# Cross-attention of a Perceiver layer: swapped value product with row sums in a PSUM bank, and that product ahead of the score tile in each slot

**Profile.** How to read it: one execution, slowest core, us unless ns; L and a number is a source line. 1 busy time by engine, 2 the same in 40 slices (tenths; PEclk the granted TensorE clock), 3 DMA queues, 4 the chain that set the end, 5 groups by cost and what they waited for, 6 DMA issues and landing times.

```text
span 889.6 us, 16567 instructions
## 1 busy us (share of the span) xinstructions
PE 817.8 (92%) x5746; PEld 705.1 (79%) x5746; DVE 494.6 (56%) x913; ACT 594.4 (67%) x976; POOL 524.0 (59%) x373
## 2 busy tenths in 40 slices
PE   5899999999999999999999999999999787777875
PEld 2668888888888888888888888898888785675663
DVE  5335554654555555545554555556545785576653
ACT  3367777777777876777676767777776775546633
POOL 3267767667786868586667776777675761201100
PEclk9799999999999999999999999999999899999977
DMA  7122313222222223132303131313132210000000
GB/s 242 53 71 76 101 48 101 74 75 75 74 74 74 75 73 97 50 104 67 116 32 121 50 97 50 98 50 100 48 98 98 94 58 1 2 1 12 13 13 13
DMA packets 51233, 61.57 MB, mean 69 GB/s; under 512 B 6896, under 2 KB 37888, under 8 KB 51200
## 3 DMA queue, kind: packets, MB, share of 16 engines
q1 hardware_dynamic: 51200, 61.13, 22.6%
HBM read 60.07 MB, written 1.05 MB: 69 GB/s over the span
## 4 chain that ended last, share of the span: by engine, by line
PE 80%; DVE 11%; ACT 4%; issue 4%; POOL 2%; DMA 0%; DVEq 0%; POOLq 0%; ACTq 0%
PE low L1238 32%; PE high L1277 29%; PE low L1225 2%; PE low L1297 2%; PE high L1365 2%; PE high L1460 2%; PE low L1288 2%; DVE prob L852 1%; PE low L1405 1%; DVE nmax_a L1047 1%; PE low L1254 1%; PE low L1488 1%; PE low L1433 1%; POOL pt_lo L464 1%; PE high L1520 1%
## 5 line engine op out<-in xcount | busy, mean ns | idle before, releaser
L464 POOL TENSOR_TENSOR pt_lo<-prob,pt_hi 128x512 fp32r<-128x512 f32 (+1 forms) x202 | 263.0, 1302 | 185.6 <-ACT pt_hi L603 185.2
L1277 PE MATMUL high<-cn_hi,pt_hi 128*128 128x258 f32 (+1 forms) x832 | 243.0, 292 | 5.7 <-POOL pt_lo L464 2.4
L839 DVE TENSOR_TENSOR top<-low,top 128x512 f32<-128x512 f32 (+1 forms) x176 | 121.6, 691 | 208.5 <-ACT prob L591 208.2
L1277 PE MATMUL high<-cn_lo,pt_hi 128*128 128x256 f32 (+1 forms) x832 | 235.6, 283 | 0.0
L1277 PE MATMUL high<-cn_hi,pt_lo 128*128 128x258 f32 (+1 forms) x832 | 235.5, 283 | 0.0
L591 ACT ACTIVATE prob<-low 128x512 f32<-128x512 f32 x192 | 114.7, 597 | 144.8 <-PE low L1238 139.6
L1277 PEld LDWEIGHTS high<-cn_hi,pt_hi 128*128 128x128 f32 (+1 forms) x832 | 158.5, 191 | 17.9 <-issue 4.3
L1277 PEld LDWEIGHTS high<-cn_hi,pt_lo 128*128 128x128 f32 (+1 forms) x832 | 158.8, 191 | 4.7
L1277 PEld LDWEIGHTS high<-cn_lo,pt_hi 128*128 128x128 f32 (+1 forms) x832 | 158.9, 191 | 0.0
L852 DVE TENSOR_TENSOR prob<-prob,low 128x512 f32<-128x512 f32 (+1 forms) x208 | 140.6, 677 | 2.3 <-PE low L1254 2.3
L603 ACT ACTIVATE pt_hi<-prob 128x512 fp32r<-128x512 f32 (+1 forms) x208 | 131.6, 633 | 14.1 <-PE high L1277 5.3
(11 more groups left out here) (189 smaller groups left out, 997.0 us busy)
## 6 DMA issues: line engine op xcount, KB each, us to landing
raw_t<-in_ctx_t SPq DMA_DIRECT2D x48, 512.0 KB, 3.6
raw_n<-in_ctx_nat SPq DMA_DIRECT2D x48, 512.0 KB, 3.8
raw_t<-in_ctx_t SPq DMA_DIRECT2D x16, 65.0 KB, 1.9
raw_n<-in_ctx_nat SPq DMA_DIRECT2D x16, 65.0 KB
xs<-in_x SPq DMA_DIRECT2D x2, 512.0 KB, 3.9
prob<-in_w_gate SPq DMA_DIRECT2D x1, 1024.0 KB, 5.0
prob<-in_w_up SPq DMA_DIRECT2D x1, 1024.0 KB, 6.0
prob<-in_w_down SPq DMA_DIRECT2D x1, 1024.0 KB, 5.3
```

Of the source, the lines that this page charges most:

```text
L464: pool.tensor_tensor(pt_lo[0:n, at, :], prob[0:n, par, t, :], pt_hi[0:n, at, :].bitcast(F32), ALU.subtract).then_inc(pt_lo_ok, 1)
L839: dve.tensor_tensor(top[0:n, :], from_[0:n, :], prob[0:n, par, 0, :] if u == 1 else top[0:n, :], ALU.max).then_inc(bank_free, 1)
L1277: last = pe.matmul(acc_ps[j][:, 0:w], p_t[0:n, h, j * P:(j + 1) * P], c_n[0:n, t, 0:w], start=(t == 0 and i == 0), stop=(t == NT - 1 and i ...
```

**Old kernel.**

| | before |
|---|---|
| measured, median of 3 runs (range) | 890.53 us (890.0 to 893.4) |
| the profiled execution: time, span | 891.34 us, 889.6 us |
| TensorE: matmuls, share of the span | 817.8 us, 92% |
| VectorE | 494.6 us, 56% |
| ScalarE | 594.4 us, 67% |
| GpSimd | 524.0 us, 59% |
| chain that ended last, by engine | PE 80%, DVE 11%, ACT 4% |
| from 360 to 460 us: PE, DVE, ACT, POOL busy | 98.84, 54.83, 73.44, 70.48 us |

**Reference program.**

```python
q = (x @ Wq).reshape(b, n, HEADS, DIM_HEAD).transpose(0, 2, 1, 3)   # x: layernorm, (16, 64, 256)
k = (context @ Wk)...      # context: (16, 1601, 256)
v = (context @ Wv)...
scores = jnp.einsum('bhnd,bhmd->bhnm', q, k) * scale
attn = jax.nn.softmax(scores, axis=-1)
out = jnp.einsum('bhnm,bhmd->bhnd', attn, v)
out = out.transpose(0, 2, 1, 3).reshape(b, n, HIDDEN)
return out @ Wo + bo
```

**Patch.** The context becomes the stationary operand of `pv` and the probabilities the moving one, so that the accumulators come out transposed, two banks for each parity of the batch; `turn_acc` and the normalising of accumulators are gone. VectorE adds the probability tiles of a batch in a PSUM bank (`add_p`). That sum is split in two, and `sums` multiplies it with blocks of ones to sum over the partitions and to spread the result. `invert` takes the reciprocal, and `take_heads` multiplies by it when it takes the head outputs. In each slot but two of the even batches, and but those of the first batch, `pv` stands ahead of the score tile. In the last batch GpSimd makes all remainders, where VectorE made every second one before.

```diff
 # TensorE
-                parts = ((pt_hi, cn_hi, DA), (pt_lo, cn_hi, DA), (pt_hi, cn_lo, D))
-                for j in range(NJ):
...
-                    for i, (p_t, c_n, w) in enumerate(parts):
-                        last = pe.matmul(acc_ps[j][:, 0:w], p_t[0:n, h, j * P:(j + 1) * P], c_n[0:n, t, 0:w],
...
+                pe.wait_ge(pt_lo_ok, b * NT + (t + 1))
+                if t == 0 and more_than_one(b):
+                    pe.wait_ge(acc_lo_ok, (b - 1) * KD)
+                for k in range(KD):
+                    for i, (c_n, p_t) in enumerate(((cn_hi, pt_hi), (cn_hi, pt_lo), (cn_lo, pt_hi))):
+                        last = pe.matmul(acc_ps[2 * par + k][:, :], c_n[0:n, t, k * P:(k + 1) * P], p_t[0:n, h, :],
                                          start=(t == 0 and i == 0), stop=(t == NT - 1 and i == 2), skip_group_check=True)
                 last.then_inc(pv_ok, 1)
 
-            def turn_acc(b, par, k, o):
...
+            def sums(b, par, o):
+
+                pe.wait_ge(sum_lo_ok, b + 1)
+                pe.wait_ge(sides_ok, 1)
+                for i, s in enumerate((sum_hi, sum_lo)):
+                    for h in range(2):
+                        last = pe.matmul(o[:, 0:NJ * S], sides[:, h * DH:h * DH + P],
+                                         s[:, par, :].rearrange("p (j h r) -> p h j r", j=NJ, h=2)[:, h],
+                                         start=(i == 0 and h == 0), stop=(i == 1 and h == 1), skip_group_check=True)
+                last.then_inc(sums_ok, 1)
...
                     here = pieces(par, t, more, last)
-                    late = par == 0 and t == 11
-                    if late:
+                    first = not starts(b) and not (par == 0 and t in (9, 10))
+                    if first:
                         pv(b, par, t)
...
-                    if t in (1, 2) and not starts(b):
-                        if t == 2:
-                            pe.wait_ge(acc_lo_ok, b * KD - 1)
-                        turn_acc(b - 1, 1 - par, t - 1, move_ps)
...
+                    if t == 2 and not starts(b):
+                        pe.wait_ge(acc_lo_ok, b * KD - 1)
+                        sums(b - 1, 1 - par, acc_ps[2 - 2 * par])
...
-                    if not late:
+                    if not first:
                         pv(b, par, t)
 # VectorE
-            def normalise(b, par):
...
+            def add_p(b, par, t):
+                n = cols(t)
+                dve.wait_ge(exp_ok, b * NT + (t + 1))
+                if t > 1:
+                    dve.wait_ge(added, b * NA + (t - 1))
+                elif not starts(b):
+                    dve.wait_ge(sum_lo_ok, b)
+                dve.tensor_tensor(p_sum[0:n, :], prob[0:n, par, 0, :] if t == 1 else p_sum[0:n, :], prob[0:n, par, t, :],
+                                  ALU.add).then_inc(added, 1)
+
+            def split_sum(b, par):
+                dve.wait_ge(sum_hi_ok, b + 1)
+                dve.tensor_tensor(sum_lo[:, par, :], p_sum[:, :], sum_hi[:, par, :].bitcast(F32), ALU.subtract
+                                  ).then_inc(sum_lo_ok, 1)
+
+            def invert(b, par, from_):
+                dve.wait_ge(sums_ok, b + 1)
+                dve.reciprocal(rinv[:, :, par, :], from_[:, 0:NJ * S].rearrange("p (j r) -> p j r", j=NJ)
+                               ).then_inc(rinv_ok, 1)
...
+                    if t < NT - 1:
+                        add_p(b, par, t + 1)
```

More of the change, by code:

```diff
@@ L39, in perceiver_layer @@
     NG = len(GR)
-    DA = D + 2
     AH, AD = 16, D // 16
@@ L77, in perceiver_layer @@
         ct_lo = sb("ct_lo", [P, KD, MP], F32R)
-        cn_hi = sb("cn_hi", [P, NT, DA], F32R)
-        cn_lo = sb("cn_lo", [P, NT, DA], F32R)
+        cn_hi = sb("cn_hi", [P, NT, D], F32R)
+        cn_lo = sb("cn_lo", [P, NT, D], F32R)
         qp_hi = sb("qp_hi", [P, 2, KD, NQ], F32R)
@@ L87, in perceiver_layer @@
         prob = sb("prob", [P, 2, NT, NQ])
-        acc_n = prob[:, :, NT - 2:NT, :].rearrange("p a t q -> p a (t q)").rearrange("p a (j d) -> p a j d", j=NJ)
+        sum_hi, sum_lo = (t[:, :, KD - 1, :] for t in (acc_hi, acc_lo))
+        p_sum = move_ps
         pt_hi = sb("pt_hi", [P, 4, NQ], F32R)
@@ L92, in perceiver_layer @@
         row_top = sb("row_top", [P, NJ])
-        rinv = sb("rinv", [P, 2, NJ])
+        rinv = sb("rinv", [P, NJ, 2, S])
         stats = sb("stats", [P, RT, 6])
@@ L123, in perceiver_layer @@
         bias_k2 = sb("bias_k2", [P, KD, 2])
-        ones = sb("ones", [P, P])
+        sides = sb("sides", [P, 2 * P], F32R)
+        ones = sides[:, P:2 * P].bitcast(F32)
         w_abs = sb("w_abs", [P, 3, 2])
@@ L238, in perceiver_layer @@
         pt_lo_ok = sem("pt_lo_ok")
-        pt_lo_odd_ok = sem("pt_lo_odd_ok")
         pv_ok = sem("pv_ok")
-        acc_ok = sem("acc_ok")
+        added = sem("added")
+        sum_hi_ok = sem("sum_hi_ok")
+        sum_lo_ok = sem("sum_lo_ok")
+        sums_ok = sem("sums_ok")
         rinv_ok = sem("rinv_ok")
-        acc_n_act = sem("acc_n_act")
-        acc_n_dve = sem("acc_n_dve")
-        acc_turned = sem("acc_turned")
         acc_hi_ok = sem("acc_hi_ok")
@@ L270, in perceiver_layer @@
         masks_ok = sem("masks_ok")
+        sides_ok = sem("sides_ok")
         causal_ok = sem("causal_ok")
@@ L294, in starts, with more_than_one @@
             return isinstance(b, int) and b == 0
-        def last_batch(b):
-            return isinstance(b, int) and b == NB - 1
+        def more_than_one(b):
+            return not (isinstance(b, int) and b < 2)
         NF = 2 * KD
+        NA = NT - 1
         LEAD = 4
@@ L325, in perceiver_layer @@
         y_first = [ps[0], None, ps[1], None]
-        last_pair = [b[:, :].rearrange("p (j b r) -> p j b r", j=2, b=2) for b in acc_ps[2:4]]
-        move_pair = move_ps[:, :].rearrange("p (j b r) -> p j b r", j=2, b=2)
+        last_pair = [b[:, :].rearrange("p (j b r) -> p j b r", j=2, b=2) for b in acc_ps[0:2]]
+        loop_pair = [b[:, :].rearrange("p (j b r) -> p j b r", j=2, b=2) for b in (acc_ps[3], acc_ps[2])]
         block = ctx.enter_context(nc.Block())
@@ L420, in _ @@
             sp.wait_ge(pv_ok, (NB - 2) * NT + 4)
+            sp.wait_ge(added, (NB - 2) * NA + 3)
             load_ffn(0, "w_gate")
@@ L423, in _ @@
             sp.wait_ge(pv_ok, (NB - 2) * NT + 8)
+            sp.wait_ge(added, (NB - 2) * NA + 7)
             load_ffn(1, "w_up")
             batch(NB - 1, False, False)
-            sp.wait_ge(acc_turned, (NB - 1) * KD)
+            sp.wait_ge(sums_ok, NB - 1)
             load_ffn(2, "w_down")
@@ L441, in _ @@
             pool.memset(nhalf[:, :], -0.5).then_inc(pads_ok, 1)
-            pool.memset(cn_hi[:, :, D:D + 1].bitcast(F32), 1.0).then_inc(pads_ok, 1)
-            pool.memset(cn_hi[:, :, D + 1:DA].bitcast(F32), 0.0).then_inc(pads_ok, 1)
             pool.wait_ge(ident_ok, 1)
@@ L457, in split_n @@
                 pool.wait_ge(n_hi_ok, b * NG + g + 1)
-                pool.tensor_tensor(cn_lo[0:n, lo:hi, 0:D], raw_n[0:n, g % 2, 0:hi - lo, :],
-                                   cn_hi[0:n, lo:hi, 0:D].bitcast(F32), ALU.subtract).then_inc(n_lo_ok, 1)
+                pool.tensor_tensor(cn_lo[0:n, lo:hi, :], raw_n[0:n, g % 2, 0:hi - lo, :],
+                                   cn_hi[0:n, lo:hi, :].bitcast(F32), ALU.subtract).then_inc(n_lo_ok, 1)
             def split_p(b, par, t):
@@ L474, in batch @@
                 for t in range(NT):
-                    if t < NT - 1 and (more_n or t % 2 == 1):
+                    if t < NT - 1:
                         split_p(b, par, t + 1)
@@ L498, in _ @@
             pool.memset(own[:, :], 1.0).then_inc(masks_ok, 1)
-            pool.memset(ones[:, :], 1.0).then_inc(masks_ok, 1)
+            pool.memset(sides[:, :].bitcast(F32), 1.0).then_inc(masks_ok, 1)
             pool.wait_ge(masks_ok, 3)
+            pool.memset(sides[:, DH:P].bitcast(F32), 0.0).then_inc(sides_ok, 1)
             pool.affine_select(out=causal2[:, :, :], in_=causal2[:, :, :], compare_op=ALU.is_ge, fill=MASKED,
@@ L584, in split_n @@
                 act.wait_ge(ld_n[g % 2], (b * 2 + (g // 2 + 1)) * 16)
-                act.activation(cn_hi[0:n, lo:hi, 0:D], raw_n[0:n, g % 2, 0:hi - lo, :], ACT.Copy).then_inc(n_hi_ok, 1)
+                act.activation(cn_hi[0:n, lo:hi, :], raw_n[0:n, g % 2, 0:hi - lo, :], ACT.Copy).then_inc(n_hi_ok, 1)
             def take_scores(b, par, u, from_):
@@ L608, in split_qp, with split_acc @@
                                from_[:, :].rearrange("p (j b r) -> p j b r", j=NJ, b=2), ACT.Copy).then_inc(qp_hi_ok, 1)
-            def normalise(b, par):
[L611 to L618, removed]
+            def split_sum(b, par):
+                act.wait_ge(added, b * NA + NA)
+                act.activation(sum_hi[:, par, :], p_sum[:, :], ACT.Copy).then_inc(sum_hi_ok, 1)
+            def split_acc(b, par, k):
+                act.wait_ge(pv_ok, b * NT + NT)
+                if k == KD - 1:
+                    act.wait_ge(sums_ok, b + 1)
```

(100 more changed lines are left out.)

**Predicted.** The prediction took TensorE to bound the cross-attention loop, busy 98 to 99% of nearly every stretch. Its terms summed as 890.5 - 13 + 41 + 8 = 926 us, range 900 to 950.

**Effect.** The kernel now needs 9.7% more time.

The changed kernel takes 979.01 us (median of 4 runs, 976.97 to 982.67) against 891.96 us: a ratio of 1.0975, 95% interval 1.0919 to 1.1031. It is slower by 87 us, where 36 were forecast.

A forecast was written before the change was run, and what follows sets the result against it.

The forecast's parts named there:

- 13 us saved on TensorE: Cross-attention loop: dropping the accumulators' transposes saves about 16 us of issue and 4 of waits, sums add about 7; net 13 us.
- 41 lost because the remainders of the probabilities come late: Plain slots: one slot of 2.82 us against a 3.42 us chain loses 0.30 us a slot, 17 x 8 x 0.30 = 41 us.
- 8 lost on a longer wait for the maxima: Odd batches: the spread of the maxima loses the product hiding row maximum and shift, about 1 us for each of eight.
- The argument that VectorE's additions fit beside the other passes: VectorE in the loop: twelve additions a batch, about 0.68 us each, fit beside a slot's other two passes.
- the 4 us of waits beside the transposes: TensorE at the accumulators' transposes: some 4 us of waits beside them go away with the change.
- the sums, priced at 7 us: TensorE: four added products of 256 columns a batch, 0.12 us for 256 columns, about 7 us in all.
- The rival named in the prediction: Loop: ScalarE and GpSimd have the split ready in time, only 13 us saved, 877 us; chance of faster 0.08.

**Why the prediction was wrong.**

The forecast was a sum: 13 us saved on TensorE, 41 lost because the remainders of the probabilities come late, and 8 lost on a longer wait for the maxima. The direction and the mechanism named were right. What failed were the size of what the order costs, a term that was left out, and the gain.

**The main cause, named rightly and, with what hangs on it, sized too low.** The forecast was that the product ahead of the score leaves ScalarE and GpSimd one slot too few to make the remainder of the probabilities, 0.30 us a slot and 41 us in all. The new order of product and score is the largest part of the loss. With only the order put back, the kernel takes 920.6 us instead of 979.0; with the order kept and the split of the next query's input moved back, 956.2; and with both put back 891.1. So the order costs 58 to 65 us of the 87.

In the run at 956.2 the product waits for the remainder 49 times in the loop, 25.9 us in records; with both put back it never waits for it there. With the 0.17 us that each record hides (0.71 lost where 0.54 is shown), that is an estimate of 34 us, not far from the forecast of 41: the waits were fewer than forecast (49, where 17 slots in each of eight pairs, two slots to a wait, make 68) and longer (0.71 us for 0.60). With ScalarE's order in a slot turned round, the wait over loop and what follows fell from 30.8 us to 4.7, so the chain through ScalarE's program order is the right one. No run took this wait alone away; its share of the order's cost is read from the waits and not measured by itself.

**What the order costs beside that was priced too low.** The forecast gave 8 us for the spread of the maxima in odd batches, the transposes that hand each row's maximum out. Against the run with both put back, that wait is 6.6 us longer (13.3 for 6.7). But the turn of the maxima in even batches, the transposes ahead of the row maximum, also lost the product that hid ScalarE's copy and VectorE's maximum behind the last score: 9.7 us more (12.9 for 3.2), not in the sum. And TensorE's busy time is 25 us longer (830.5 for 805.1): an estimate of 8 us of that is the hidden part of the waits above, some 5 are first products after a wait (0.50 us for 0.40), and the rest is put down to the clock that falls behind the waits, which no run measured apart. These terms with the remainder's recorded 25 us (30.8 for 5.8) are 67 us, measured 65.

**A term that was left out: the split of the next query's input, one slot later.** The diff moved it from slot 6 to slot 7 and the prediction passed over it. There its second half meets a 2.54 us GpSimd subtraction and takes 2.73 us instead of 0.69. The maximum that TensorE needs next stands behind it on VectorE. TensorE idles 4.21 us in each of six even batches; in five of them it comes back at half clock, and in the sixth the clock falls 1.1 us later. Moving that split alone back to slot 6 gains 23 us with the product ahead; with the product behind, both edits together are 29.5 us better than the order alone.

The Trainium skill, SBUF — State Buffer, section "SBUF: two separate sides", says that VectorE instructions with two SBUF inputs and GpSimd instructions that read SBUF share one pair of ports by an exclusive lock, so that the later one blocks for the whole of the other. The trace agrees: the second half of the split ended 0.55 us after the subtraction it met, and took 0.69 us where GpSimd was free.

**The argument that VectorE's additions fit beside the other passes** held as a count: with both put back, seven pairs of batches in the loop take 589.6 us for 598.1 before. It overlooked that VectorE works in program order too, so what matters is what stands ahead of the one maximum that TensorE waits for.

**The gain was put at 13 us and none arrived.** With the swapped product and the sums alone the kernel takes 891.05 us, a ratio of 0.999 (0.9972 to 1.0007). The loop does gain: those seven pairs take 8.5 us less. But the first turn of the maxima comes 3.1 us later (96.19 for 93.08), and at the last turn the kernel is 5.4 us ahead (685.75 for 691.18). What follows the loop loses those; why was not settled. Of the 13 us, the 4 us of waits beside the transposes stand in no row of the kernel before (TensorE's idle time ahead of them is 0.0), and the sums, priced at 7 us, also wait 4.9 us for their operand.

So the 53 us between forecast and result are 16 on the order (65 for 49), 23 on the late split and 13 on the gain, 52 us. The rival named in the prediction, that ScalarE and GpSimd run far enough ahead to have the remainder ready, is refuted by the 27.1 us for which the changed kernel waits for it.

**What to carry to other kernels.**

Turning round two pieces of one engine's slot keeps its work but shortens the loop through the others: follow each engine's program order around that loop, and compare it with the slots that lie between, for the rare consumers (here the maxima, once a batch) as well as for the regular one. Price also each small instruction that a diff moves, by what it stands in front of and which other engine is busy at that moment. Covering a wait at the place where it shows helps little when another engine's order sets it: the product put back behind the score in two slots of a pair gained about 6 us, put back everywhere 65.

**What the runs showed of the hardware.**

- TensorE's granted clock was 1.00 before the idle time of 4.21 us, 0.50 for some 8 us behind it, and 1.00 again; those are 2.4 and 1.2 GHz. It fell to 0.50 too behind waits of 2.84 us, and in some pairs but not in others behind one of 1.57. In the run with the product back in two slots, a stretch of some 10 us at 0.50 made a pair 3.3 us longer (95.6 us for 92.2 to 92.4). The Trainium skill, TensorE: Matmul & The Clock Gate, section "What's actually happening", says that the clock is gated between just these two levels by how busy TensorE has been; the trace agrees.
- A VectorE subtraction with two SBUF inputs (128x512) took 0.69 us with GpSimd free and 2.73 us when it started behind a 2.54 us GpSimd subtraction. A rounding copy of the same size took 0.43 us with GpSimd free, and 0.90 to 2.53 us in slots where GpSimd was working.
- A VectorE reciprocal of 128x256 out of PSUM took 1.75 us, where a sum of 128x512 took 0.69.
